# Which queue loads what at the start: group 1's transposed x from GpSimd's DMA queue, both halves of the q and k weights from ScalarE's

## The chip, the cores and the metric

The kernel runs on all 8 cores of one Trainium2 chip, each core on one batch row and with no traffic between cores. The metric is device time in microseconds (us) of the slowest core, as the median of several runs. Each core has five engines that matter here: PE (TensorE: matmuls and transposes into PSUM), DVE (VectorE), ACT (ScalarE), POOL (GpSimd) and SP (SyncE, which only issues DMAs). ACT and POOL can issue DMAs too; each of the three issuers has its own DMA queue, and all three queues are served by the same 16 DMA engines of the core.

## What is computed

A post-LayerNorm layer on x of shape (8, 1024, 256), float32: an attention-like block with running sums, then a feed-forward block with integer weights.

```python
qkv = einsum('btd,ed->bte', rms_norm(x), w_qkv)
q, k, v = split(qkv, 3)
q, k = rms_norm(q), rms_norm(k)
w = exp(k)
kv = cumsum(w * v, axis=1)
w = cumsum(w, axis=1)
y = sigmoid(q) * kv / (w + 1e-06)
u, g = split(einsum('bte,fe->btf', y, w_swiglu), 2)
a = x + einsum('btd,ed->bte', u * silu(g), w_out)
x = layernorm(x + a)
f = (silu(x @ wg.T) * (x @ wu.T)) @ wd.T        # 768 hidden, int32 weights / 127
x = layernorm(x + f)
```

## The kernel before

The 1024 rows of a core are worked in 8 tiles of 128 rows, two tiles to a group, so there are groups 0 to 3. Every float32 operand of a matmul is split into a high and a low float16 part (`_hi`/`_h` and `_lo`/`_l`), and a product is the sum of high x high, high x low and low x high.

The order of work on each engine is written out by hand, as a list of calls at the end of each engine's block; semaphores carry the dependencies, one semaphore for each load. An engine works its list strictly in order, so an operation that waits holds up all that stands behind it.

The part that matters here is the start. These transfers are needed first, all from HBM into SBUF:

- **x0** and **x1**, the first two tiles of x, 128 KB each (`load_first_x`, L238). PE transposes them itself (`first_xT_part`, L294, four transposes of 128x128); ACT takes the squares of each (`x_squares`, L739) and copies the transposed tiles to float16 (`first_xT_hi_part`, L726); DVE makes their low parts (`first_xT_lo_part`, L968).
- **qk0** and **qk1**, the two chunks (128 contraction rows each) of the q and k columns of `w_qkv_t`, 256 KB each, 128 rows of 2 KB, into `qkv_st`. ACT splits the q columns of a chunk (`qk_hi_part`, L714), DVE the k columns (L940), and DVE makes the low part of both (`qk_lo_part`, L944).
- **v**, the v columns of both chunks, 256 KB, 256 rows of 1 KB (L248, then L949 and L953 on DVE).
- **xT1**, the rows of group 1 from an x that the host has already transposed, 256 KB, 256 rows of 1 KB, into `xT_in`. Its high part is a cast on DVE (`xT_hi_part(1)`, L972), its low part L976 on DVE.
- behind these, 256 KB each: the x tiles of groups 1 to 3 (L245), the transposed x of groups 2 and 3 (L241), and then w_swiglu and w_out.

ACT's list at the start is: issue qk0, issue xT1, a table load, squares of tile 0, squares of tile 1, `qk_hi_part(0)`, `first_xT_hi_part(0)`, `first_xT_hi_part(1)`, `qk_hi_part(1)`, squares of the q and k of tile 0 (`qk_squares`, L747 and L749), and so on. DVE's is: `qk_hi_part(0)`, `qk_lo_part(0)`, the low parts of tiles 0 and 1, `qk_hi_part(1)`, `xT_hi_part(1)`, `qk_lo_part(1)`, then v. PE begins with ten matmuls on zeros (`keep_warm`, L287), then the four transposes, one more on zeros, then the q and k product of tiles 0 and 1 (L301, L306, L312). The product of tile 0 is complete with the L312 matmul that needs `qk_lo_part(1)`; it sets `qk_filled`, for which ACT's `qk_squares(0)` waits.

POOL begins with `constants`: the identity matrix for the transposes (`ident`, L1225 and L1227), and constants that scans and powers use later (L1230 to L1232). Its three other DMAs are the loads of the integer weights, which are turned into float16 on the way (`load_gate`, `load_up`, `load_down`, L1237).

Of the kernel before, what the change touches and what calls it, by code (L numbers as in the profile page):

```python
# [28 lines left out]
QK, V = slice(0, 2 * D), slice(2 * D, QKV)  # L29
# [3 lines left out]
WS = 256.0  # L33
# [33 lines left out]
def post_ln_layer_kernel(nc, x, x_t, w_qkv_t, w_swiglu_t, w_out_t, w_gate_t, w_up_t, w_down_t, out):  # L67
# [3 lines left out]
    def by_chunk(w):  # L71
        return w.rearrange("(c p) n -> p c n", p=P)

    ctx = ExitStack()
    with ctx:
        def sb(name, shape, dt=FP32):
            return ctx.enter_context(nc.sbuf_tensor(name, shape, dt))

        def sem(name):
            return ctx.enter_context(nc.semaphore(name))  # L80

        qkv_st = sb("qkv_st", [P, KC, QKV])
        qkv_hi = sb("qkv_hi", [P, KC, QKV], FP16)
# [20 lines left out]
        xT_in = sb("xT_in", [P, KC, SEQ])  # L104
# [56 lines left out]
        def rows(g):  # L161
            return slice(g * GT, (g + 1) * GT)
# [4 lines left out]
        w_in = {n: sem(f"{n}_loaded") for n in ("qk0", "qk1", "v", "swi", "wo", "gate", "up", "down")}  # L167
        first_x_loaded = [sem(f"first_x_loaded{t}") for t in range(TT)]
        xT_loaded = [sem(f"xT_loaded{g}") for g in range(NG)]
# [4 lines left out]
        qk_hi_done = [sem(f"qk_hi_done{c}") for c in range(KC)]  # L174
# [60 lines left out]
        @block.sync  # L235
        def _(sp):
            def load_first_x(t):
                sp.dma_start(x_in[:, t, :], x_tiles[:, t, :]).then_inc(first_x_loaded[t], 16)  # L238

            def load_xT(g):  # L240
                sp.dma_start(xT_in[:, :, rows(g)], by_chunk(x_t)[:, :, rows(g)]).then_inc(xT_loaded[g], 16)  # L241

            def load_x(g):
                tiles = slice(g * TT, (g + 1) * TT)
                sp.dma_start(x_in[:, tiles, :], x_tiles[:, tiles, :]).then_inc(x_loaded[g], 16)  # L245

            def load_qkv(name, c, cols):
                sp.dma_start(qkv_st[:, c, cols], by_chunk(w_qkv_t)[:, c, cols]).then_inc(w_in[name], 16)  # L248

            def load_swiglu():  # L250
                sp.dma_start(swi_st[:, :, :], by_chunk(w_swiglu_t)).then_inc(w_in["swi"], 16)

            def load_out_weights():
                sp.dma_start(wo_st[:, :, :], by_chunk(w_out_t)).then_inc(w_in["wo"], 16)

            load_first_x(0)
            load_first_x(1)
            load_qkv("qk1", slice(1, 2), QK)
            load_qkv("v", slice(0, KC), V)
            load_x(1)  # L260
            load_xT(2)
            load_x(2)
            load_xT(3)
            load_x(3)
            load_swiglu()
            load_out_weights()

            for g in range(LAST - 1):
                tiles = slice(g * TT, (g + 1) * TT)
                sp.wait_ge(out_ready, TT * (g + 1))  # L270
                sp.dma_start(out_tiles[:, tiles, :], s2[:, tiles, :]).then_inc(stored, 16)
            for n in range((LAST - 1) * TT, LAST * TT):
                sp.wait_ge(out_ready, n + 1)
                sp.dma_start(out_tiles[:, n, :], s2[:, n, :]).then_inc(stored, 16)
            n = LAST * TT + 1
            sp.wait_ge(last_out_ready, TT)
            sp.dma_start(out_tiles[:, n, :], s2[:, n, :]).then_inc(stored, 16)
            sp.wait_ge(stored, 16 * (LAST - 1 + 2 * TT))
# [422 lines left out]

        @block.scalar
        def _(act):
            def load_xT(g):

                act.dma_start(xT_in[:, :, rows(g)], by_chunk(x_t)[:, :, rows(g)]).then_inc(xT_loaded[g], 16)

            def load_first_weights():

                act.dma_start(qkv_st[:, 0:1, QK], by_chunk(w_qkv_t)[:, 0:1, QK]).then_inc(w_in["qk0"], 16)  # L710

            def qk_hi_part(c):
                act.wait_ge(w_in[f"qk{c}"], 16)
# [103 lines left out]
            def layer_norm2(g):  # L817

                for n in range(g * TT, (g + 1) * TT):
                    layer_norm2_tile(n)  # L820

            load_first_weights()
            load_xT(1)
            nc.scalar.preload_act_table(ACT.Exp)
            x_squares(0)
            x_squares(1)
# [95 lines left out]
        def _(dve):  # L922
# [3 lines left out]
            def epsilon_records():  # L926
# [3 lines left out]
                nc.vector.memset(st1[:, :, 8:9], D * LN_EPS / 4)  # L930
                nc.vector.memset(st2[:, 0:NT - 1, 8:9], D * LN_EPS)
                nc.vector.memset(st2[:, NT - 1:NT, 8:9], D * LN_EPS * ROWS * ROWS).then_inc(eps_ready, 1)

            def qk_hi_part(c):
                dve.wait_ge(w_in[f"qk{c}"], 16)
                nc.vector.tensor_scalar_mul(qkv_hi[:, c, QK], qkv_st[:, c, QK], WS).then_inc(qk_hi_done[c], 1)

            def qk_hi_part(c):
                dve.wait_ge(w_in[f"qk{c}"], 16)
# [179 lines left out]
            zeros_for_warm_up()  # L1119
            epsilon_records()  # L1120
            qk_hi_part(0)
            qk_lo_part(0)
            first_xT_lo_part(0)
            first_xT_lo_part(1)
            qk_hi_part(1)
            xT_hi_part(1)
            qk_lo_part(1)
# [94 lines left out]
        def _(pool):  # L1222
            def constants():

                nc.gpsimd.memset(ident[:, :], 0.0).then_inc(const_step, 1)  # L1225
                pool.wait_ge(const_step, 1)
                nc.gpsimd.affine_select(out=ident[:, :], in_=ident[:, :], compare_op=ALU.not_equal, fill=1.0, base=0,  # L1227
                                        pattern=[[-1, P]], channel_multiplier=1).then_inc(const_step, 1)
                pool.wait_ge(const_step, 2)
                nc.gpsimd.tensor_scalar(ident_127[:, :], ident[:, :], ROWS, None, ALU.mult).then_inc(const_step, 1)  # L1230
                nc.gpsimd.memset(neg_half[:, :], -0.5)
                nc.gpsimd.memset(ones[:, :], 1.0).then_inc(const_step, 1)  # L1232
                pool.wait_ge(const_step, CONSTS)

            def load_int_weights(name, dst, src):

                pool.dma_start(dst[:, :, :], by_chunk(src)).then_inc(w_in[name], 16)  # L1237

            def load_gate():
                load_int_weights("gate", gate_w, w_gate_t)  # L1240

            def load_up():
                load_int_weights("up", up_w, w_up_t)

            def load_down():
                load_int_weights("down", down_w, w_down_t)
# [5 lines left out]
            def x_epsilons(g):  # L1252

                tiles = slice(g * TT, (g + 1) * TT)
                pool.wait_ge(ssx_ready, TT * (g + 1))
                for i, factor in enumerate((4.0, 1.0)):
                    last = nc.gpsimd.tensor_scalar(eps_qk[:, tiles, i], ssx[:, tiles], RMS_EPS,
                                                   factor * RMS_EPS * WS * WS, ALU.add, ALU.mult)
                last.then_inc(eps_qk_ready, 1)
                nc.gpsimd.tensor_scalar(argx[:, tiles], ssx[:, tiles], RMS_EPS, 4 * WS * WS, ALU.add,  # L1260
                                        ALU.mult).then_inc(argx_ready, 1)
# [62 lines left out]
            def last_rstd2(t):  # L1324
# [3 lines left out]
                nc.gpsimd.tensor_tensor(rstd2[:, n:n + 1], mv2[:, n, 1:2], neg_half[:, 0:1],  # L1328
                                        ALU.pow).then_inc(last_rstd2_ready, 1)

            constants()
            x_epsilons(0)
            rx_power(0)
# [86 lines left out]
```

## Time and profile before

| | us |
|---|---|
| median of 3 runs | 86.56 (86.49 to 86.93) |
| the profiled execution | 86.56 |
| its span on the slowest core (core 2), from the first to the last instruction | 84.6 |
| spans of the eight cores | 82.6 to 84.6 |
| busy share of the span: PE, DVE, ACT, POOL | 91%, 76%, 64%, 62% |
| granted TensorE clock, means of the cores | 0.983 to 1.000 of full speed |

Between the profiled execution's own time and the span of its slowest core lie 2.0 us, outside the first and last instruction. PE is 91% busy over the whole span, but in the first ten microseconds most of its work is the matmuls on zeros, which compute nothing. The DMA engines are nearly always busy from 2 to 14 us, and idle for long stretches afterwards.

### The profile page before, as it was taken

To read this page: it belongs to the slowest core of one execution; us is meant where nothing else is said; L and a number is where in the kernel's file an instruction comes from. 1 tells how busy PE (TensorE), PEld (TensorE's weight loads), DVE (VectorE), ACT (ScalarE), POOL (GpSimd) and SP (SyncE) were. 2 spreads that over 40 slices of the span, in tenths; PEclk is the share of its full clock that TensorE was granted. 3 is DMA by queue.
4 is the path that set the end of the run, shared out by engine and by line. 5 is a ranking of instruction groups with operands and counts; after the bars stand their busy time and mean duration, and the time that the engine had idled before them with its cause. 6 is when DMAs were issued, how large, how long until landed. Compare 5 with 4: busy or idle time off the path is not lost.

```text
span 84.6 us, 1786 instructions; the slowest of 8 cores (82.6 to 84.6 us)
## 1 busy us (share of the span) xinstructions
PE 77.3 (91%) x611; PEld 60.5 (71%) x611; DVE 64.6 (76%) x121; ACT 54.4 (64%) x133; POOL 52.3 (62%) x89
## 2 busy tenths in 40 slices
PE   4999699999999999999999999999999999999600
PEld 1351266674687779987888988889888988888400
DVE  1106846999999999999999998996987087438750
ACT  2633299999899979960399632279551956557630
POOL 5108058799689997851289946681346387079740
PEclk9999999999999999999999999999999999999985
DMA  0978997000190480019000000000000000000474
GB/s 27 264 126 245 373 320 251 5 4 0 13 172 9 43 147 4 0 8 176 10 0 0 8 0 0 0 0 0 0 8 0 0 0 0 0 8 0 152 239 105
DMA packets 5480, 5.74 MB, mean 68 GB/s; under 512 B 352, under 2 KB 4960, under 8 KB 5472
## 3 DMA queue, kind: packets, MB, share of 16 engines
q1 hardware_dynamic: 3584, 3.80, 14.4%
q0 software_dynamic: 1328, 1.18, 9.8%
q10 hardware_dynamic: 560, 0.66, 4.0%
q8 instruction: 5, 0.08, 0.4%
q14 instruction: 3, 0.02, 0.1%
HBM read 5.77 MB, written 1.05 MB: 81 GB/s over the span
## 4 chain that ended last, share of the span: by engine, by line
PE 63%; ACT 11%; DMA 8%; POOL 6%; issue 4%; DVE 2%; SPq 1%; POOLq 1%; ACTq 0%
PE ps L447 25%; PE ps L484 11%; PE ps L384 9%; DMA qkv_st<-w_qkv_t 8%; PE ps L418 6%; PE ps L364 6%; PE ps L338 3%; ACT junk_x L739 3%; ACT junk_qk L747 2%; ACT junk_qk L749 2%; POOL y L1283 2%; POOL xT_l L1250 1%; POOL gate_w L1237 1%; SPq L238 1%; POOL rx L1266 1%
## 5 line engine op out<-in xcount | busy, mean ns | idle before, releaser
L1296 POOL TENSOR_TENSOR h_l<-h,h_h 128x512 f16<-128x512 f32 (+1 forms) x10 | 10.5, 1058 | 7.1 <-ACT h_h L804 7.1
L1008 DVE RECIPROCAL rec<-cum_w 128x256 f32<-128x256 f32 x8 | 13.7, 1727 | 0.0
L1060 DVE SCALAR_TENSOR_TENSOR h<-ps,h 128x512 f32<-128x512 f32 (+1 forms) x13 | 8.1, 637 | 5.4 <-PE ps L447 3.8
L804 ACT CAST h_h<-h 128x512 f16<-128x512 f32 (+1 forms) x13 | 7.5, 581 | 6.2 <-DVE h L1060 6.2
L798 ACT ACTIVATE h<-ps 128x512 f32<-128x512 f32 (+1 forms) x13 | 7.2, 562 | 5.8 <-PE ps L447 5.8
L1283 POOL TENSOR_TENSOR y<-y,rec 128x256 f32<-128x256 f32 x8 | 5.8, 727 | 4.4 <-DVE rec L1008 2.4
L447 PE MATMUL ps<-x1T_h,up_w 128*128 128x256 f16 x48 | 7.4, 273 | 0.0
L447 PE MATMUL ps<-x1T_l,up_w 128*128 128x256 f16 x48 | 7.4, 273 | 0.0
L447 PE MATMUL ps<-x1T_h,gate_w 128*128 128x256 f16 x48 | 7.4, 273 | 0.0
L447 PE MATMUL ps<-x1T_l,gate_w 128*128 128x256 f16 x48 | 7.4, 273 | 0.0
L1291 POOL TENSOR_TENSOR p_l<-pr,p_h 128x512 f16<-128x512 f32 x4 | 4.6, 1154 | 4.1 <-ACT p_h L779 4.1
L484 PE MATMUL ps<-down_w,h_h 128*128 128x256 f16 x44 | 6.4, 273 | 0.0
L484 PE MATMUL ps<-down_w,h_l 128*128 128x256 f16 x44 | 6.3, 273 | 0.0
L287 PE MATMUL ps<-zeros 128*128 128x512 f16 x11 | 5.0, 623 | 1.2 <-DVE zeros L924 1.2
L1287 POOL TENSOR_TENSOR y_l<-y,y_h 128x512 f16<-128x512 f32 x4 | 4.6, 1157 | 1.5 <-ACT y_h L771 1.5
L785 ACT ACTIVATE x_in<-x_in,nmr,rstd 128x256 f32<-128x256 f32 x8 | 4.4, 591 | 1.8 <-POOL nmr L1307 1.8
L447 PEld LDWEIGHTS ps<-x1T_l,up_w 128*128 128x128 f16 x48 | 4.6, 98 | 0.8 <-DVE x1T_l L1053 0.2
L985 DVE SCALAR_TENSOR_TENSOR kv<-ps,rx,wk 128x256 f32<-128x256 f32 x8 | 3.6, 464 | 1.9 <-PE ps L338 1.6
L447 PEld LDWEIGHTS ps<-x1T_l,gate_w 128*128 128x128 f16 x48 | 4.7, 98 | 0.5
L447 PEld LDWEIGHTS ps<-x1T_h,gate_w 128*128 128x128 f16 x48 | 4.7, 98 | 0.5
L447 PEld LDWEIGHTS ps<-x1T_h,up_w 128*128 128x128 f16 x48 | 4.6, 98 | 0.6
L1276 POOL TENSOR_TENSOR rqk<-argqk,neg_half 128x4 f32<-128x4 f32 (+1 forms) x5 | 4.5, 893 | 0.6
(130 smaller groups left out, 214.6 us busy)
## 6 DMA issues: line engine op xcount, KB each, us to landing
x_in<-x SPq DMA_DIRECT2D x3, 256.0 KB, 8.0
qkv_st<-w_qkv_t SPq DMA_DIRECT2D x2, 256.0 KB, 7.2
xT_in<-x_t SPq DMA_DIRECT2D x2, 256.0 KB, 7.7
swi_st<-w_swiglu_t SPq DMA_DIRECT2D x1, 512.0 KB, 6.9
out<-s SPq DMA_DIRECT2D x2, 256.0 KB, 3.0
gate_w<-w_gate_t POOLq DMA_DIRECT2D x1, 384.0 KB, 5.5
up_w<-w_up_t POOLq DMA_DIRECT2D x1, 384.0 KB, 5.2
down_w<-w_down_t POOLq DMA_DIRECT2D x1, 384.0 KB, 6.1
```

The lines of the kernel that those rows point to most:

```text
L287: mm(ps[:, bank, :], zeros[:, 0:P], zeros[:, :], start=True, stop=True)
L364: last = nc.tensor.transpose(halves(bank)[:, c, t * P:(t + 1) * P], src[:, t, c * P:(c + 1) * P], ident[:, :])
L384: last = mm(halves(bank)[:, j, :], w_part[:, c, cols], y_part[:, g, c, :], start=(opens and j == 0 and c == 0), stop=(closes and c == KC - 1),
L418: last = mm(halves(O_BANKS[g])[:, t, :], p_part[:, g, c, t * P:(t + 1) * P], w_part[:, c, :], start=(opens and t == 0 and c == 0), stop=(c ...
L447: last = mm(halves(bank)[:, i, :], w[:, c, cols], x_part[:, g, c, :], start=(opens and i == part.start and c == 0), stop=(closes and c == ...
L484: last = mm(f_tile(g, t), part[:, k, i, t * P:(t + 1) * P], down_w[:, 2 * jp + i, :], start=opens, stop=(i == 1 and k in (F_CLOSED_LOW if ...
L798: nc.scalar.activation(h[:, k % HB, part], halves(GATE_BANKS[q])[:, part], ACT.Silu, scale=DEQ).then_inc(silgate_ready, 1)
L804: nc.scalar.copy(h_h[:, k, part], h[:, k % HB, part]).then_inc(h_hi, 1)
L1008: nc.vector.reciprocal(rec[:, g, c, :], cum_w[:, g, c, :]).then_inc(rec_ready, 1)
L1060: nc.vector.scalar_tensor_tensor(h[:, k % HB, part], halves(UP_BANKS[q])[:, part], DEQ, h[:, k % HB, part], ALU.mult, ALU.mult).then_inc(h ...
L1283: nc.gpsimd.tensor_mul(y[:, g, c], y[:, g, c], rec[:, g, c]).then_inc(y_ready[g], 1)
L1296: nc.gpsimd.tensor_sub(h_l[:, k, part], h[:, k % HB, part], h_h[:, k, part]).then_inc(h_lo_pool, 1)
```

## The change

Three loads change place. xT1 leaves ACT's queue and is the first thing that POOL does, ahead of `constants`. qk1 leaves SP's queue, where it was third behind x0 and x1, and is issued by ACT right behind qk0. SP's queue is one DMA shorter, and v is third there. Nothing else is changed: no wait, no computation, no order on PE or DVE. (The diff also removes a definition in the DVE block that the next one of the same name replaced anyway.) The line numbers of the changed kernel are lower by 1 to 9.

```diff
@@ sync
             load_first_x(0)
             load_first_x(1)
-            load_qkv("qk1", slice(1, 2), QK)
             load_qkv("v", slice(0, KC), V)
@@ scalar
-            def load_xT(g):
-                act.dma_start(xT_in[:, :, rows(g)], by_chunk(x_t)[:, :, rows(g)]).then_inc(xT_loaded[g], 16)
-            def load_first_weights():
-                act.dma_start(qkv_st[:, 0:1, QK], by_chunk(w_qkv_t)[:, 0:1, QK]).then_inc(w_in["qk0"], 16)
+            def load_qk(c):
+                act.dma_start(qkv_st[:, c:c + 1, QK], by_chunk(w_qkv_t)[:, c:c + 1, QK]).then_inc(w_in[f"qk{c}"], 16)
...
-            load_first_weights()
-            load_xT(1)
+            load_qk(0)
+            load_qk(1)
             nc.scalar.preload_act_table(ACT.Exp)
@@ gpsimd
+            def load_xT(g):
+                pool.dma_start(xT_in[:, :, rows(g)], by_chunk(x_t)[:, :, rows(g)]).then_inc(xT_loaded[g], 16)
...
+            load_xT(1)
             constants()
             x_epsilons(0)
```

On ACT, at the head of its list, before (`qkv_st` takes the weights, here qk0; `xT_in` the transposed x, here xT1; L714 and L726 are the casts to float16):

```order
L710 DMA qkv_st<-w_qkv_t 128x512
L706 DMA xT_in<-x_t 128x2x256
L824 ACT_TABLE_LOAD
L739 ACTIVATE junk_x,ssx<-x_in 128x256 x2
L714 ACTIVATE qkv_hi<-qkv_st 128x256
L726 CAST xT_h<-ps 128x2x128 x2
L714 ACTIVATE qkv_hi<-qkv_st 128x256
L747 ACTIVATE junk_qk,ssqk<-ps 128x256
```

and now:

```order
L705 DMA qkv_st<-w_qkv_t 128x512 x2
L819 ACT_TABLE_LOAD
L734 ACTIVATE junk_x,ssx<-x_in 128x256 x2
L709 ACTIVATE qkv_hi<-qkv_st 128x256
L721 CAST xT_h<-ps 128x2x128 x2
L709 ACTIVATE qkv_hi<-qkv_st 128x256
L742 ACTIVATE junk_qk,ssqk<-ps 128x256
```

ACT still issues two DMAs; the second is now qk1.

On POOL, from the end of the program's own start-up to the first work on data, before (`ident` is the identity, `ones` and `neg_half` are the other constants):

```order
L1221 UNCONDITIONAL_BRANCH
L1225 MEMSET ident 128x128
L1227 ISA
L1227 AFFINE_SELECT ident<-ident 128x128
L1230 TENSOR_SCALAR ident<-ident 128x128
L1231 MEMSET neg_half 128x8
L1232 MEMSET ones 128x256
L1257 TENSOR_SCALAR eps_qk<-ssx 128x2 x2
```

and now:

```order
L1212 UNCONDITIONAL_BRANCH
L1228 DMA xT_in<-x_t 128x2x256
L1216 MEMSET ident 128x128
L1218 ISA
L1218 AFFINE_SELECT ident<-ident 128x128
L1221 TENSOR_SCALAR ident<-ident 128x128
L1222 MEMSET neg_half 128x8
L1223 MEMSET ones 128x256
L1252 TENSOR_SCALAR eps_qk<-ssx 128x2 x2
```

The load of xT1 stands ahead of every constant.

## Rows read from the trace of the kernel before

**Rows 1.** Span and mean granted TensorE clock of each core.

```profile
core 0: 82.6 us, clock 0.994
...
core 2: 84.6 us, clock 0.983
...
core 6: 84.2 us, clock 0.986
```

**Rows 2.** Chain of waits, core 2: start us, us, what.

```profile
1.63 7.06 DMA qkv_st<-w_qkv_t
...
8.71 0.42 ACT qkv_hi L714
...
10.42 0.47 ACT junk_qk L747 x2
...
26.52 0.66 PE ps L364 x4
```

**Rows 3.** Windows, core 2: length, each engine's busy us, clock, DMA share, GB/s.

```profile
40.00:55.00 15.00, 15.00 (x138) 13.27 (x137) 14.48 (x24) 7.86 (x14) 10.42 (x13) 1.00 0.02 3
```

**Rows 4.** Timeline, core 2: start us, us, engine, line, operation, idle before and releaser.

```profile
0.73 0.85 SPq L238 DMA_DIRECT2D x_in<-x  x2
...
1.17 0.46 ACTq L706 DMA_DIRECT2D xT_in<-x_t  x1
...
1.63 0.90 SPq L248 DMA_DIRECT2D qkv_st<-w_qkv_t  x2
...
2.10 0.31 POOL L1232 MEMSET ones<- 128x256 f32 x1
...
2.57 0.47 SPq L245 DMA_DIRECT2D x_in<-x  x1
...
5.42 1.06 PE L294 MATMUL ps<-ident,x_in 128*128 128x128 f32 x4
...
5.65 0.42 ACT L739 ACTIVATE junk_x<-x_in 128x256 bf16<-128x256 f32 x1 [1.78 <-DMA x_in<-x]
...
8.71 0.30 DVE L940 TENSOR_SCALAR qkv_hi<-qkv_st 128x256 f16<-128x256 f32 x1 [0.86 <-DMA qkv_st<-w_qkv_t]
8.92 0.42 DVE L972 CAST xT_h<-xT_in 128x512 f16<-128x512 f32 x1
...
9.26 0.69 DVE L944 SCALAR_TENSOR_TENSOR qkv_lo<-qkv_st,qkv_hi 128x512 f16<-128x512 f32 x1
```

**Rows 5.** DMA issues, core 2: count, KB each, median us to landing.

```profile
x_in<-x SPq DMA_DIRECT2D x3, 256.0 KB, 8.0
...
xT_in<-x_t ACTq DMA_DIRECT2D x1, 256.0 KB, 6.9
```

**Rows 6.** The same for the tile qkv_st alone: qk0, qk1 and v.

```profile
DMA to landing us min/median/max: 3.0/7.1/7.3
```

**Rows 7.** Queues, core 2, from 4 to 5 us: q10 is ACT's, q1 SP's.

```profile
q10 hardware_dynamic: 70, 0.07, 60.4%
q1 hardware_dynamic: 14, 0.02, 21.8%
```

**Rows 8.** Timeline, core 0.

```profile
6.87 0.42 ACT L714 ACTIVATE qkv_hi<-qkv_st 128x256 f16<-128x256 f32 x1
...
7.46 0.42 DVE L972 CAST xT_h<-xT_in 128x512 f16<-128x512 f32 x1
...
8.97 0.39 ACT L747 ACTIVATE junk_qk<-ps 128x256 bf16<-128x256 f32 x1 [1.68 <-PE ps L312]
```

**Rows 9.** Timeline, core 2: a DMA that POOL issues.

```profile
20.67 0.94 POOL L1237 DMA_DIRECT2D gate_w<-w_gate_t  x1
```

**Rows 10.** Windows, core 2, columns as in rows 3: first bytes of both kinds of DMA.

```profile
1.75:2.00 0.25, 0.25 (x2) 0.00 (x0) 0.00 (x0) 0.25 (x1) 0.25 (x1) 1.00 0.42 123
...
22.00:23.00 1.00, 1.00 (x9) 0.65 (x7) 1.00 (x3) 0.71 (x4) 0.37 (x1) 1.00 0.00 0
23.00:24.00 1.00, 1.00 (x7) 0.59 (x6) 1.00 (x2) 1.00 (x6) 0.90 (x1) 1.00 0.84 92
```

More of the change, by code:

```diff
@@ L932, in epsilon_records @@
                 nc.vector.memset(st2[:, NT - 1:NT, 8:9], D * LN_EPS * ROWS * ROWS).then_inc(eps_ready, 1)
-            def qk_hi_part(c):
-                dve.wait_ge(w_in[f"qk{c}"], 16)
-                nc.vector.tensor_scalar_mul(qkv_hi[:, c, QK], qkv_st[:, c, QK], WS).then_inc(qk_hi_done[c], 1)
             def qk_hi_part(c):
```

## The prediction

> **What bounds the kernel now.** I read the spans of the cores first, then the chain of waits, then the timeline of the first ten microseconds. The slowest core is core 2 with 84.6 us; core 0, which runs the same program, needs 82.6 [rows 1]. The chain of core 2 begins with the transfer of qk1: issued at 1.63, landed 7.06 us later, at 8.69. Then comes ACT's cast of it at 8.71, and ACT's squares of q and k at 10.42 [rows 2]. Near 26.52 it passes to PE [rows 2], and further on PE is busy without a gap [rows 3]. So the time is made of a start that waits for data, a middle in which ACT, DVE and POOL hand results around, and a dense PE part. A delay at the start should reach the end almost whole, and the two cores show it: core 0 has its cast at 6.87 and its squares at 8.97 [rows 8], 1.84 and 1.45 us earlier than core 2, and ends 2.0 us earlier. I take one for one from the squares to the end.
>
> What ends last in front of the squares is not the cast on ACT alone. PE needs qk1's low part, and on DVE three operations stand in a row: L940 (its k columns) at 8.71, L972 (the cast of xT1) at 8.92, L944 (the low part) at 9.26 [rows 4]. **L972 stands between the two halves of the work on qk1, so the low part waits for both transfers, qk1 and xT1.** Before, xT1 landed at 1.17 + 6.9 = 8.07 [rows 4, 5], ahead of qk1, and cost only its own 0.34 us. That is the place where this change is decided.
>
> **The change part by part.**
>
> *qk1 to ACT's queue.* Its issue moves from SP's third place (1.63) to ACT's second (1.17), 0.46 us earlier [rows 4]. What counts more is what lies ahead of it. Before, xT1 had been issued ahead of qk1, and between 4 and 5 us ACT's queue moved 70 packets and SP's 14 [rows 7]: with x0 and x1 nearly through, those of ACT were xT1's and the few of SP were qk1's. So transfers from SP and ACT go nearly in the order of issue. Now qk1 holds xT1's place. If nothing else shared the engines it would land at 8.07 instead of 8.69, a gain of 0.62 us; ACT could take it then: core 0 casts qk1 at 6.87 with the same list of work ahead of it [rows 8], and core 2's squares of tile 1 at 5.65 [rows 4] leave it time for that work before 8.07. The largest gain that a row shows is core 0's state, 1.84 us.
>
> *xT1 to POOL's queue.* The issue costs POOL what its other loads cost, 0.94 us [rows 9], and `constants`, which ended at 2.41, end near 3.35. The identity stands ahead of the last constant (2.10) and is so ready by about 3.1; PE's transposes start at 5.42 behind the matmuls on zeros [rows 4]. POOL's first work on data waits for the squares of tile 1, which start at 5.65. Both are covered, with over 2 us to spare, so 0; if the issue took 2.3 us longer than that row says, the transposes would start late.
>
> When do its bytes move? The first bytes of SP's and ACT's loads come 1.0 us after the issue began (0.73 [rows 4] to 1.75 [rows 10]). The load that POOL issues at 20.67 [rows 9] moves nothing before 23.0 [rows 10], 2.3 us later. From 0.7 that makes 3.0 us, an estimate from these rows. The Trainium skill ("DMA: Bandwidth & Descriptors", section "Specifications") puts the first byte of a GpSimd DMA at about 1 us; by that it would be 1.7 here, and xT1 would compete with x0 and qk0 already. The rows disagree, and I go by them.
>
> *Three queues at once.* No row of this trace shows POOL's queue against the other two, so I bound it. Sizes: x0 and x1 128 KB each, qk0, qk1, xT1 and v 256 KB each. Before qk1 and xT1 are both there, 128 + 128 + 3 x 256 = 1024 KB have to move, before the change as after it. Near 3.0 us x0 and half of qk0 are in. From there to the end of qk1, SP and ACT have 64 + 128 + 128 = 320 packets left (qk0, x1, qk1; the packets of q and k weights carry 2 KB, those of x 1 KB), and POOL has 256. If POOL gets every second packet, xT1 is through before qk1, and qk1 lands after the same 1024 KB as before: **no gain and no loss.** If it gets every third, qk1 ends after 256 + 512 + 160 = 928 KB, and xT1's last 96 packets go beside 192 of v, up to 1216 KB. In the trace v, the next 256 KB, landed at 2.1 + 7.3 = 9.4 [rows 6], 0.71 us after qk1, or 360 KB per us; 192 KB are then 0.53 us. xT1 would land at 9.2, L972 would start there and not at 8.92, and the low part is 0.3 us later. So the gain on qk1 is paid back at L972 for every share between a third and a half: 0 to +0.3 us. I take +0.05.
>
> *x1 is later.* POOL's packets go beside x1's from 3.0 on. At one packet each that is up to 128 KB, 0.36 us at the same rate. On core 2 x1's squares start at 5.65, and qk1 is awaited until 8.69, 3.04 us later; core 0's work from there to its cast would fit in less than half of that (an estimate), so the wait covers it: 0. On a core that waits for x1 and not for qk1 it costs 0.36, but such cores have up to 2.0 us before they are the slowest [rows 1].
>
> *v and what follows.* SP's queue is one transfer shorter; v and the x tiles are issued about 0.46 us earlier, but the same bytes move. Their readers stand behind L972 or later: 0.
>
> Sum: 86.56 + 0.05, so **86.6 us**. The profiled execution took 86.56, its span 84.6 and 2.0 outside it, and is itself the median of the runs shown. A measurement of this kernel can tell about 0.5%, 0.43 us, from no change.
>
> **The rivals.**
>
> *Rival 1, faster: the third queue adds throughput.* xT1 comes in beside the others at no cost to them, qk1 lands in xT1's old slot. For it: between 4 and 5 us core 2 moved only 84 packets [rows 7] while both queues had work. Against it: the same 16 engines serve all three, and xT1 would have to be there by 8.3 (8.92 less 0.62) from a start 1.3 us later than theirs. It gives -0.62 on core 2, and 85.9 us; 84.7 if every core gets to core 0's state.
>
> *Rival 2, slower: xT1 becomes the late one.* POOL's queue starts 1.3 us after the others and gets less than a third. It decides from the point where xT1 lands after 8.92, the start of L972; everything behind it on DVE, qk1's low part and v, waits. At v's slot (9.4) it costs 0.48, 87.0 us. At the slot of the x tiles of group 1, issued at 2.57 and landing 8.0 later [rows 4, 5], 10.57, it costs 1.65 and gives 88.2. The Trainium skill (the same page, section "Queues, rings and completion order") says that an engine goes round its queues packet by packet; that is the third's share of above, at this rival's edge. By rows 7 SP and ACT did not share evenly, so I give the rule no more than that.
>
> *Rival 3, the change does nothing: neither order nor queue matters,* since the cores take turns at the memory and the late landing is that of the slowest DMA engine, whichever transfer it carries. 86.56. I count it with my forecast, as the time can't tell them apart.
>
> **How the numbers follow.** Forecast with rival 3: 0.38, 86.6, its own range 86.2 to 87.0. Rival 1: 0.28. Rival 2: 0.34; I put it above rival 1 because DVE needs the later of two transfers and one core of eight is enough to set the time. The range takes in -0.75 (a little past rival 1's price) and +1.0 (v's slot and a third of the way to the last bound): 85.8 to 87.6. Faster by over 0.5% 0.28, within 0.38, slower 0.34.
>
> **What the next profile would show.** POOL's DMA at 0.7 for 0.9 us, its first packets near 3.0; ident ready by 3.1; transposes at 5.42 still. qk1's cast on ACT at 8.1 to 8.7 on the slowest core and no later. On DVE the idle time moves from L940 to L972: if L972 names the DMA of xT1 as what it waited for, the trade has happened; if it starts before 8.9 on every core and names nothing, rival 1 is right; after 9.3, rival 2. Wrong altogether would be a longer POOL issue, or a core whose squares of q and k move and whose end does not.

## The result and the profile after

| | before | changed |
|---|---|---|
| median of 20 runs each, us | 86.70 (86.28 to 97.04) | 87.27 (86.73 to 89.21) |
| ratio of the times, 95% interval | | **1.0067** (1.0050 to 1.0084) |
| the profiled execution, us | 86.56 | 87.26 |
| its slowest core | core 2, 84.6 | core 3, 85.4 |

The change makes the kernel slower, by 0.67% or 0.57 us. In some executions of either kernel the cores of one die, or of both, show a lower granted clock and the time is longer (97.04 is such a one); the ratios here and below leave these out. Before, the fastest core needed 82.6 us and the slowest 84.6 [rows 1]; now they lie closer together and higher, from 84.5 to 85.4:

```profile
core 3: 85.4 us, clock 0.993
core 4: 84.5 us, clock 0.990
```

Its chain of waits on core 3 (start us, us, what) answers to [rows 2]:

```profile
1.26 7.93 DMA xT_in<-x_t
9.63 0.61 DVE qkv_lo L935
11.98 1.31 PE ps L337 x12
```

It begins with another transfer: xT1 in place of qk1. From it the chain goes to qk1's low part on DVE, which does not read xT1 at all. The timeline of the same core (start us, us, engine, line, operation, idle time before and what ended it) shows how that comes about:

```profile
0.74 0.89 ACTq L705 DMA_DIRECT2D qkv_st<-w_qkv_t  x2
...
1.26 0.92 POOL L1228 DMA_DIRECT2D xT_in<-x_t  x1 [0.82 <-POOLq L1409]
...
3.58 0.30 POOL L1223 MEMSET ones<- 128x256 f32 x1
...
6.41 0.42 ACT L734 ACTIVATE junk_x<-x_in 128x256 bf16<-128x256 f32 x1 [2.37 <-DMA x_in<-x]
...
6.83 0.40 ACT L709 ACTIVATE qkv_hi<-qkv_st 128x256 f16<-128x256 f32 x1
7.13 0.62 ACT L721 CAST xT_h<-ps 128x256 f16<-128x256 f32 x2
7.65 0.42 ACT L709 ACTIVATE qkv_hi<-qkv_st 128x256 f16<-128x256 f32 x1
...
8.53 0.28 DVE L931 TENSOR_SCALAR qkv_hi<-qkv_st 128x256 f16<-128x256 f32 x1
9.21 0.43 DVE L963 CAST xT_h<-xT_in 128x512 f16<-128x512 f32 x1 [0.40 <-DMA xT_in<-x_t]
9.55 0.68 DVE L935 SCALAR_TENSOR_TENSOR qkv_lo<-qkv_st,qkv_hi 128x512 f16<-128x512 f32 x1
10.15 0.42 DVE L940 TENSOR_SCALAR qkv_hi<-qkv_st 128x512 f16<-128x512 f32 x1
...
10.72 0.39 ACT L742 ACTIVATE junk_qk<-ps 128x256 bf16<-128x256 f32 x1 [2.65 <-PE ps L311]
```

Three things are to be seen here, beside [rows 4].

- **xT1 is late.** DVE had ended the k columns of qk1 (L931, 8.53) and stood idle for 0.40 us until xT1 was there. Before, the same cast (L972) followed L940 without a wait.
- **qk1 is early, and nobody notices.** ACT's second cast of the weights (L709 at 7.65) waited for nothing; before, on core 2, it had waited for qk1 [rows 2]. But ACT worked up to it without a gap from 6.41, where the squares of tile 1 had waited 2.37 us for x1. So x1 has taken the place of qk1 as what ACT waits for.
- **POOL's DMA begins at 1.26 and not at 0.7**, behind 0.82 us in which POOL waited for its own sequencer.

xT1 landed 7.9 us after its issue; from ACT's queue it had taken 6.9 on core 2 [rows 5]. Most of that time its bytes did not move at all. The queues of core 3 in the stretches from 4 to 5 and from 5 to 6 us (packets, MB, share of the 16 engines; q0 is POOL's queue, q1 SP's, q10 ACT's) show no packet of POOL's in the first one and 10 in the second:

```profile
q10 hardware_dynamic: 45, 0.08, 38.3%
q1 hardware_dynamic: 44, 0.04, 30.9%
...
q10 hardware_dynamic: 41, 0.07, 26.7%
q0 software_dynamic: 10, 0.04, 23.6%
```

Its first packet is at 5.6 on this core and between 4.9 and 6.0 on all eight: 3.6 to 4.7 us after the issue began.

The other cores agree. The two starts that matter, read from the eight timelines before (b) and after (a); "waited" is DVE's idle time that ended with the landing of xT1:

| core | 0 | 1 | 2 | 3 | 4 | 5 | 6 | 7 | mean |
|---|---|---|---|---|---|---|---|---|---|
| xT1's cast on DVE, b | 7.46 | 8.15 | 8.92 | 7.75 | 8.36 | 8.79 | 9.04 | 7.79 | 8.28 |
| the same, a | 8.33 | 9.38 | 8.78 | 9.21 | 8.26 | 9.49 | 8.43 | 9.68 | 8.95 |
| waited, a | 0 | 0.72 | 0.62 | 0.40 | 0.86 | 0.57 | 0 | 1.21 | 0.55 |
| first squares of q and k, b | 8.97 | 9.65 | 10.42 | 9.26 | 9.85 | 10.29 | 10.54 | 9.30 | 9.78 |
| the same, a | 9.87 | 10.89 | 10.29 | 10.72 | 9.77 | 11.01 | 9.93 | 11.18 | 10.46 |

The cast is 0.66 us later in the mean and the squares 0.67. The latest squares of any core go from 10.54 (core 6) to 11.18 (core 7), +0.64, and the time by +0.57. These two are not the cores with the longest spans (2 and 3). Up to the last matmul the delay is the same on every core: it starts 68.93 to 69.00 us after the squares on all eight cores of both traces. What comes behind it takes 4.7 to 5.8 us, differently from core to core: core 7's last matmul starts at 80.17 and its span is 84.9, core 3's at 79.70 with 85.4.

### The profile page after: what moved, and what is told of

Its sections match the earlier page's. It is cut to its first block, busy times and chain, and to the rows that moved or that the text cites. A ratio compares the mean times of both kernels' runs of the same rounds, so it can differ in the third digit from the quotient of the medians.

```text
span 85.4 us, 1786 instructions; the slowest of 8 cores (84.5 to 85.4 us)
## 1 busy us (share of the span) xinstructions
PE 77.1 (90%) x611; PEld 60.2 (71%) x611; DVE 64.5 (76%) x121; ACT 54.2 (64%) x133; POOL 53.1 (62%) x90
## 4 chain that ended last, share of the span: by engine, by line
PE 81%; DMA 9%; DVE 3%; issue 1%; POOL 1%; POOLq 1%
PE ps L446 25%; PE ps L383 13%; PE ps L483 11%; DMA xT_in<-x_t 9%; PE ps L363 9%; PE ps L417 6%; PE ps L337 6%; PE ps L323 3%; PE ps L325 3%; PE ps L321 3%; PE ps L311 1%; DVE qkv_lo L935 1%; POOL rstd L1323 1%; DVE s L1107 1%; POOLq L75 1%
## 5 line engine op out<-in xcount | busy, mean ns | idle before, releaser
L734 ACT ACTIVATE junk_x<-x_in 128x256 bf16<-128x256 f32 x8 | 3.3, 411 | 3.0 <-DMA x_in<-x 3.0
```

## The experiments

The starts below are means over the eight timelines of each profiled execution, in us; x1 stands for ACT's squares of tile 1, which begin 0.02 to 0.03 after x1 has landed; kv is DVE's first product behind the scores of k and v. Each ratio is against the kernel before, run beside it on the same chip, with its 95% interval. The starts are each from a single execution, and not all from one chip: the kernel before took 86.65 us beside the first group (xT1 from SP; only xT1 to POOL; before, low part first), 87.05 beside "changed, low part first", "changed, again" and "SP's later loads held back", and 87.75 beside the other three. The two rows of the changed kernel differ by up to 0.28 us at x1 and at qk1's two casts and by 0.07 or 0.08 from xT1's cast on; smaller differences between rows say little.

| kernel | x1 | qk1's cast, ACT | k cast, DVE | xT1's cast | v's cast | squares of q, k | kv | ratio |
|---|---|---|---|---|---|---|---|---|
| before | 5.38 | 7.86 | 8.07 | 8.28 | 9.22 | 9.78 | 12.39 | 1 |
| changed | 5.99 | 7.26 | 8.11 | 8.95 | 9.89 | 10.46 | 13.06 | 1.0067 |
| xT1 from SP, third | 5.99 | 7.25 | 8.11 | 8.41 | 9.35 | 9.92 | 12.53 | 0.9988 (0.9959 to 1.0017) |
| before, only xT1 to POOL | 4.85 | 8.17 | 8.30 | 8.57 | 9.52 | 10.10 | 12.89 | 1.0027 (0.9990 to 1.0064) |
| before, low part first | 5.40 | 8.06 | 8.14 | 9.17 | 9.51 | 9.74 | 12.63 | 1.0013 (0.9983 to 1.0044) |
| changed, low part first | 5.71 | 6.97 | 7.83 | 9.15 | 9.49 | 9.36 | 12.46 | 1.0020 (0.9989 to 1.0052) |
| changed, again | 5.71 | 7.04 | 7.83 | 8.87 | 9.81 | 10.38 | 12.99 | 1.0074 (1.0033 to 1.0114) |
| constants ahead of xT1's load | 5.92 | 7.23 | 8.04 | 12.38 | 13.33 | 14.02 | 17.89 | 1.0575 (1.0445 to 1.0704) |
| xT1 from SP, qk1 in two halves | 5.38 | 7.87 | 8.18 | 8.43 | 9.38 | 9.94 | 12.54 | 1.0004 (0.9928 to 1.0081) |
| xT1 from SP, its cast on ACT | 5.83 | 7.08 | 7.96 | 8.12 | 9.32 | 9.50 | 12.58 | 1.0037 (0.9966 to 1.0108) |
| SP's later loads held back | 5.94 | 7.17 | 8.06 | 8.32 | 9.26 | 9.83 | 12.52 | 1.0186 (1.0132 to 1.0239) |

### The changed kernel without POOL's queue

```diff
@@ sync
             load_first_x(1)
+            load_xT(1)
             load_qkv("v", slice(0, KC), V)
@@ gpsimd
-            load_xT(1)
             constants()
```

> The changed kernel with xT1 taken off POOL and put third on SP's queue, in qk1's old place; qk1 stays on ACT's. Theory A (xT1 comes late because POOL's queue delivers it late, and DVE's cast of it holds up qk1's low part): xT1 lands before 8.3 us, the cast waits no more than 0.2 us, ACT's first squares of q and k come at 9.7 to 9.9 on the mean of the cores (after: 10.46, before: 9.79); ratio to before 0.995 to 1.002. Theory B (the loss is x1's: qk1 beside it on ACT's queue brings x1 0.6 us later, and ACT and DVE stand behind it): x1's squares stay at 6.0 on the mean, and the ratio stays at 1.005 to 1.009.

Measured: 86.63 us, ratio 0.9988. **The whole loss is gone with POOL's queue**, though qk1 is still on ACT's. On core 3 DVE's row runs without a wait:

```profile
8.63 0.28 DVE L932 TENSOR_SCALAR qkv_hi<-qkv_st 128x256 f16<-128x256 f32 x1
8.83 0.42 DVE L964 CAST xT_h<-xT_in 128x512 f16<-128x512 f32 x1
9.17 0.68 DVE L936 SCALAR_TENSOR_TENSOR qkv_lo<-qkv_st,qkv_hi 128x512 f16<-128x512 f32 x1
```

One core of eight still waited for xT1 (core 6, 0.74 us). What did not come is a gain. qk1 is cast on ACT 0.6 us earlier than before, and the k columns on DVE at 8.11 against 8.07: x1 is 0.6 us later, and that eats the gain. x1 lands at 5.97 with POOL's load and without it, so the late x1 is not the work of POOL's packets, to which the prediction had put it.

### One part alone: only xT1 moves to POOL's queue

```diff
@@ scalar (before)
             load_first_weights()
-            load_xT(1)
@@ gpsimd
+            load_xT(1)
             constants()
```

> The kernel before with only xT1 moved to POOL; qk1 stays third on SP's queue. Theory A: xT1 lands at 8.2 to 9.7 as in the changed kernel and DVE waits for it; ratio 1.004 to 1.010. Theory B: x1 lands as before (5.4 on the mean) or earlier, nothing ahead of it is larger, and the ratio is 0.995 to 1.002.

Measured: 87.22 us, ratio 1.0027: less than the 1.004 to 1.010 of the late xT1, with an interval that reaches from no change into it, so the time alone decides nothing. (One core of the profiled execution, core 1, ran 86.2 us and the execution 88.04, so its spans are not used; without that core the squares are at 9.91 and kv at 12.52.) The timelines say more. Core 7 and core 4:

```profile
8.50 0.29 DVE L939 TENSOR_SCALAR qkv_hi<-qkv_st 128x256 f16<-128x256 f32 x1 [1.15 <-DMA qkv_st<-w_qkv_t]
9.28 0.43 DVE L971 CAST xT_h<-xT_in 128x512 f16<-128x512 f32 x1 [0.48 <-DMA xT_in<-x_t]
```

```profile
4.44 0.42 ACT L739 ACTIVATE junk_x<-x_in 128x256 bf16<-128x256 f32 x1 [0.41 <-DMA x_in<-x]
...
9.13 0.42 ACT L714 ACTIVATE qkv_hi<-qkv_st 128x256 f16<-128x256 f32 x1 [2.47 <-DMA qkv_st<-w_qkv_t]
```

xT1 landed at 8.12 in the mean, 1.1 us later than before and 0.8 earlier than in the changed kernel; its first packets, too, came 0.8 us earlier than there (4.2 to 5.2, 4.76 in the mean, against 5.57). With qk1 left on SP's queue DVE waits for qk1 first, and only core 7 for xT1 behind it. And x1 came in at 4.82, 0.5 us **earlier** than before, with only qk0 left on ACT's queue.

### The order on DVE: qk1's low part ahead of xT1's cast

The same exchange in the kernel before and in the changed one.

```diff
             qk_hi_part(1)
-            xT_hi_part(1)
             qk_lo_part(1)
+            xT_hi_part(1)
             v_hi_part()
```

> The control for the exchange on DVE: the kernel before with the low part of qk1 ahead of the cast of xT1. Both theories: the low part starts 0.34 us earlier on every core, the first squares at 9.45 on the mean; ratio 0.995 to 0.998 if that reaches the end, 1.000 if v, which is now later on DVE by nothing, or the rest of the start takes it back.

> The changed kernel with two calls exchanged on DVE: the low part of qk1 ahead of the cast of xT1. The loads are as changed. Theory A: qk1's low part no longer waits for xT1; it starts at 8.3 on the mean instead of 9.3, the first squares of q and k at 9.5 to 9.8; 0.7 us less than changed, ratio to before 0.995 to 1.001, unless the cast of xT1, now later, holds up v. Theory B: only the cast's own 0.34 us goes, ratio 1.002 to 1.005.

In each of the seven runs of the second, two to six of the eight cores had a granted clock near 0.83, so its 98.03 us are compared with nothing, and it was run again on another chip beside the changed kernel itself:

> The changed kernel with qk1's low part ahead of xT1's cast on DVE, once more, since no undisturbed time came of the first. By now theory A says: first squares at 9.3 to 9.5 on the mean as seen, but v's high part stands behind xT1's cast still and starts near 9.3, and from there it is 3.1 us to the first product of w and v, as in every kernel so far; so the end is that of the kernel before: ratio 0.998 to 1.004. If the squares alone set the end, 0.993 to 0.997.

> The changed kernel as it is, beside the two others on one chip: ratio 1.005 to 1.009 as measured first.

Measured: the kernel before with the exchange 86.85 us, 1.0013, where a gain had been expected: a miss. The changed kernel with it 87.22, 1.0020, beside 87.81, 1.0074 for the changed one. So in the changed kernel the exchange takes back some 0.6 us, which shows once more that the wait for xT1 is the loss. But it does so in another way than expected. Core 5 of the changed kernel with the exchange:

```profile
8.54 0.69 DVE L935 SCALAR_TENSOR_TENSOR qkv_lo<-qkv_st,qkv_hi 128x512 f16<-128x512 f32 x1
9.41 0.43 DVE L963 CAST xT_h<-xT_in 128x512 f16<-128x512 f32 x1 [0.19 <-DMA xT_in<-x_t]
9.76 0.42 DVE L940 TENSOR_SCALAR qkv_hi<-qkv_st 128x512 f16<-128x512 f32 x1
...
12.87 0.48 DVE L976 SCALAR_TENSOR_TENSOR kv<-ps,rx,wk 128x256 f32<-128x256 f32 x1 [1.50 <-ACT wk L761]
```

The squares of q and k start 1.0 us earlier in the mean than in the changed kernel (9.36 against 10.38), and kv only 0.5 (12.46 against 12.99). In the kernel before, counted from DVE's k cast, the exchange brings the squares forward by 0.11 us (1.60 instead of 1.71) and not by 0.34: the low part reads the q columns too, and on six cores it now waits 0.15 us for ACT's cast of them (L714). And kv comes 0.17 us later (4.49 instead of 4.32 behind the k cast). The chain of waits says why. Core 4 of the kernel before, without the exchange and with it:

```profile
11.41 0.40 ACT junk_x L739 x2
11.81 0.44 ACT wk L766
```

```profile
11.22 0.53 POOL argqk L1273
11.83 0.71 POOL rqk L1276
12.56 0.47 ACT wk L766
```

In the old order ACT comes to wk (the exponential of k) without having to wait. With the exchange it waits 0.26 to 0.36 us for POOL's rqk on all eight cores. The squares are earlier there, but POOL's sum in front of rqk (L1273) takes 0.49 to 0.60 us instead of 0.19 or 0.20, since it now falls beside DVE's low part of v, and it ends less than 0.1 us behind it on all eight:

```profile
11.01 0.69 DVE L953 SCALAR_TENSOR_TENSOR qkv_lo<-qkv_st,qkv_hi 128x512 f16<-128x512 f32 x1
11.22 0.53 POOL L1273 TENSOR_TENSOR argqk<-ssqk,eps_qk 128x2 f32<-128x2 f32 x1 [2.83 <-ACT junk_qk L749]
```

That DVE's work holds up POOL's is read from these times; no run took them apart. In the changed kernel with the exchange kv waits for wk in this way on four cores (0, 1, 4 and 5). On the other four it waits for the product of v on PE, which stands behind the one that needs xT1's low part (L967). Core 3's chain:

```profile
10.71 0.61 DVE xT_l L967
11.37 0.39 PE ps L325
11.76 1.31 PE ps L337 x12
```

Both ways lead through the work that DVE does behind qk1's. kv starts 3.0 to 3.2 us after v's cast in seven of the eleven rows of the table and 3.3 to 3.4 in three (in one of them only through its disturbed core 1); the row with the constants ahead, 4.6, is taken up below. From the squares it is, in the same ten, 2.6 to 2.8 us in the ones with the old order and 2.9 to 3.1 in those with the new. And the end goes with kv: in the kernel before with the exchange the mean start of the last matmul is 79.02 instead of 78.73, which is 0.22 later behind the k cast, where kv is 0.17 later and the squares are 0.11 earlier. That is why it gained nothing. So what sets the end is **how late DVE is through with xT1 and v**, and xT1's cast stands ahead of that in either order.

### xT1's load with the engines idle, and issued later

The first kernel makes SP and ACT wait for xT1 before they load anything; the second moves POOL's issue behind the constants.

```diff
@@ sync
+            sp.wait_ge(xT_loaded[1], 16)
             load_first_x(0)
@@ scalar
+            act.wait_ge(xT_loaded[1], 16)
             load_qk(0)
```

> The changed kernel, with SP's and ACT's first loads made to wait until xT1 has landed, so that POOL's DMA runs on idle engines. It is a measurement of that DMA by itself; all the rest starts late. Theory A1 (POOL's DMA always takes some 4 us to its first packet at the start of a program): first packet 3.6 to 4.7 us after the issue, as in the changed kernel. Theory A2 (it takes the 2.3 us of the later loads, and the rest was the traffic of the other two queues): first packet 2.1 to 2.6 us after the issue, landed within 4.5.

```diff
@@ gpsimd
-            load_xT(1)
             constants()
+            load_xT(1)
             x_epsilons(0)
```

> The changed kernel with POOL's constants ahead of the load of xT1, so that the same DMA is issued 1.2 to 1.8 us later. Theory A: xT1 lands later by about as much, 9.9 to 10.6 us on the mean, every core's DVE waits for it at the cast, ratio to before 1.012 to 1.025. Theory B (x1 sets the loss): nothing changes for x1, ratio 1.004 to 1.009.

Measured, alone: the issue is where it was, and from 2.75 to 3.00 us the first three packets move on core 4, none before; then 63 of some 4 KB in the next microsecond (queues in the two stretches, and the issue with its time to landing):

```profile
1.25 0.92 POOL L1230 DMA_DIRECT2D xT_in<-x_t  x1 [0.82 <-POOLq L1411]
```

```profile
q0 software_dynamic: 3, 0.01, 14.6%
...
q0 software_dynamic: 63, 0.22, 71.7%
...
xT_in<-x_t POOLq DMA_DIRECT2D x1, 256.0 KB, 3.6
```

First packets at 2.85 to 3.14 on the eight cores, 1.6 to 1.9 us after the issue, and landed at 4.5 to 4.8. So POOL's queue itself is not slow: **beside the loads of the other two queues it needs 2.7 us more to the first packet (5.57 against 2.91 in the mean), and from there to the landing 3.4 us instead of 1.7.** DVE's work, which is also missing here, is not what holds back the first packet: in the changed kernel DVE has nothing to do from 1.21 to 3.9 us at the earliest, and by 3.14 all eight cores had their first packet here. In the longer transfer the other queues and DVE's work from some 6 us on were not separated.

Measured, issued later: 92.58 us. The issue begins 1.46 us later, and xT1 lands 3.4 us later (12.36 against 8.92 in the mean); first packets at 7.6 to 9.0. Core 3:

```profile
2.72 0.95 POOL L1228 DMA_DIRECT2D xT_in<-x_t  x1 [0.31 <-POOL ones L1223]
```

```profile
13.17 0.43 DVE L963 CAST xT_h<-xT_in 128x512 f16<-128x512 f32 x1 [5.16 <-DMA xT_in<-x_t]
```

The delay of the squares is 3.56 us against the changed kernel (14.02 less 10.46), that of kv 4.83 (17.89 less 13.06), and the mean span grows from 84.8 to 89.2, 4.4 us. What comes on top arises between squares and kv: on core 3, PE did next to nothing from 9 to 14 us, and its granted clock was 0.50, the lower of its two levels (1.2 and 2.4 GHz), from 12 to 18 us (columns as in [rows 3]):

```profile
12.00:18.00 6.00, 3.75 (x11) 1.63 (x12) 2.57 (x5) 2.66 (x12) 1.72 (x4) 0.50 0.37 124
```

kv starts 4.55 us after the squares there. On cores 0 and 7, whose clock stayed at 1.00, it is 2.61 as in the changed kernel.

### What makes x1 late: qk1 in packets of 1 KB

xT1 is on SP's queue, so POOL is out of it; qk1 stays on ACT's, as two loads of half the columns each, with rows of 1 KB rather than 2.

```diff
@@ scalar
             load_qk(0)
-            load_qk(1)
+            load_qk1_half(Q)
+            load_qk1_half(K)
@@ sync
             load_first_x(1)
+            load_xT(1)
```

> The kernel without POOL's load (qk1 second on ACT's queue, xT1 third on SP's), with qk1 loaded as two DMAs of its q and its k columns, so that its rows are 1 KB like x1's and not 2 KB. Theory C (the engines take the queues packet by packet, so a neighbour with 2 KB packets takes twice the time from x1): x1 lands at 5.3 to 5.5 on the mean instead of 5.97, as beside xT1; qk1 lands 0.3 to 0.6 later, at 7.0 to 7.3; first squares at 9.4 to 9.8, ratio 0.993 to 0.999. Theory D (the order of issue decides, the packets' size does not): x1 stays at 5.9 to 6.1 and the ratio at 0.997 to 1.001.

Measured: x1 landed at 5.35. Together with the others that makes a series of x1's landings by what stands on ACT's queue behind qk0:

| behind qk0 on ACT's queue | x1 landed, mean of the cores |
|---|---|
| nothing (only xT1 moved, to POOL) | 4.82 |
| xT1, packets of 1 KB (before; before, low part first) | 5.36, 5.38 |
| qk1, packets of 1 KB | 5.35 |
| qk1, packets of 2 KB (xT1 from SP; with its cast on ACT) | 5.97, 5.81 |
| qk1, packets of 2 KB (changed; again; low part first; constants first; SP's later loads held back) | 5.97, 5.69, 5.68, 5.89, 5.91 |

The neighbour costs x1 0.53 to 0.56 us with packets of 1 KB and 0.86 to 1.15, 1.02 in the mean, with packets of 2 KB; for the first row there is only one trace. This is what comes of engines that take the queues of SP and ACT in turn, packet by packet: the queue with the larger packets then gets the larger share of the bytes. The queues of core 3 above show it directly, 45 packets against 44 from 4 to 5 us, and 0.08 MB against 0.04. The Trainium skill has this rule ("DMA: Bandwidth & Descriptors", section "Queues, rings and completion order": an engine goes round its queues at the granularity of a packet), and these landings agree with it. The prediction had read the opposite out of [rows 7]. One microsecond earlier, from 3 to 4 us, the same core of the kernel before shows turns as well:

```profile
q10 hardware_dynamic: 131, 0.15, 64.4%
q1 hardware_dynamic: 127, 0.12, 45.3%
```

For POOL's queue the packets do not come in turns. Core 3 of the changed kernel, from 7 to 8 us:

```profile
q0 software_dynamic: 26, 0.08, 51.0%
q1 hardware_dynamic: 156, 0.15, 43.4%
```

The time did not improve (1.0004, a wide interval): the early x1 is paid for with a qk1 whose second half is cast at 7.87. Core 2 of this kernel shows both:

```profile
4.48 0.42 ACT L739 ACTIVATE junk_x<-x_in 128x256 bf16<-128x256 f32 x1 [0.32 <-DMA x_in<-x]
...
7.36 0.42 ACT L714 ACTIVATE qkv_hi<-qkv_st 128x256 f16<-128x256 f32 x1 [1.53 <-DMA qkv_st<-w_qkv_t]
```

### Is there a better kernel in it: xT1's cast off DVE

```diff
@@ scalar (xT1 on SP's queue, third)
             qk_hi_part(1)
+            xT_hi_part(1)
             qk_squares(0)
@@ vector
             qk_hi_part(1)
-            xT_hi_part(1)
             qk_lo_part(1)
             v_hi_part()
-            xT_lo_part(1)
             v_lo_part()
@@ gpsimd
             rx_power(0)
+            xT_lo_part(1)
```

> The kernel without POOL's load, with DVE relieved: xT1's cast goes to ACT, behind its cast of qk1, where ACT waits 2.4 us for the first squares; xT1's low part goes to POOL, which waits there too. If the start is set by DVE's row of work behind qk1 (0.34 us for the cast and 0.6 for the low part of it), the first squares come 0.34 us earlier and the first product of w and v 0.3 to 0.9 us earlier; ratio 0.990 to 0.996. If the loads set it, ratio 0.997 to 1.001.

Measured: 88.11 us, 1.0037 with an interval that holds 1. The squares start 0.42 us earlier than with the same loads and the cast on DVE (9.50 against 9.92), kv does not (12.58 against 12.53). Here too ACT waits for POOL's rqk ahead of wk, 0.30 to 0.97 us on all eight cores, and POOL's sum in front of it (L1268) takes 0.33 to 0.71 us on seven. DVE now arrives at v before v's data on five cores of eight. Core 5:

```profile
9.22 1.14 DVE L942 TENSOR_SCALAR qkv_hi<-qkv_st 128x512 f16<-128x512 f32 x1 [0.16 <-DMA qkv_st<-w_qkv_t]
...
12.58 0.48 DVE L978 SCALAR_TENSOR_TENSOR kv<-ps,rx,wk 128x256 f32<-128x256 f32 x1 [1.49 <-ACT wk L762]
```

On this core v's cast also took 1.14 us instead of 0.42, with POOL's xT_lo_part running beside it from 8.89, and on seven of the eight it took 0.98 to 1.41; why was not tried. No kernel of this study measurably beats the one before.

### Which traffic holds up POOL's queue

```diff
@@ sync (changed)
             load_qkv("v", slice(0, KC), V)
+            sp.wait_ge(xT_loaded[1], 16)
             load_x(1)
```

> The changed kernel, with SP made to wait until xT1 has landed before it issues what stands behind v (the x tiles of group 1 and all that follows). x0, x1, qk0, qk1 and v are issued as before. Theory F (POOL's transfer is held back by how much is queued at the engines, moving or not): first packet of xT1 at 3.0 to 4.0 us, landed at 6.5 to 7.5 on the mean, DVE does not wait for it. Theory G (it is held back by what moves at the time, that is by x0, x1, qk0, qk1 and v): first packet at 4.9 to 6.0 as in the changed kernel, landed at 8 to 9 on the mean. Time: the later loads come up to 6 us later, so the ratio to before may be 1.00 to 1.03 by either; the trace of the first 10 us decides.

Measured: POOL's first packets come at 5.2 to 5.9, as in the changed kernel, so the loads behind v are not what holds them up. What is left is x0, x1, qk0, qk1 and v. Where qk1 was third on SP's queue and not second on ACT's, they came at 4.2 to 5.2. xT1 landed at 8.25, 0.7 us earlier; once its packets move, the later loads do take room. kv comes at 12.52 instead of 13.06, and still the kernel is slower, 1.0186, since the loads held back are now late. SP issues the first of them at 7.98, and on core 6 ACT waits 2.08 us for x:

```profile
7.98 0.38 SPq L245 DMA_DIRECT2D x_in<-x  x1
```

```profile
15.36 0.42 ACT L735 ACTIVATE junk_x<-x_in 128x256 bf16<-128x256 f32 x1 [2.08 <-DMA x_in<-x]
```

## Why the prediction was right or wrong

87.27 lies in the range of 85.8 to 87.6, but the likeliest case, no measurable change, did not happen; rival 2 did, to which the prediction had given 0.34. The upper end of the range was added up too high: v's slot and a third of the way to the last bound make 0.48 + 0.39 = 0.87 and not 1.0, which gives 87.4; 87.27 lies below that too.

- **Right: the place.** The prediction put the decision at xT1's cast between the two halves of DVE's work on qk1, and named the sign by which rival 2 would be known: the cast names xT1's DMA and starts after 9.3. It names it on six cores and starts at 9.38, 9.49 and 9.68 on three. Taking POOL out alone brings the time back, which shows it.
- **Wrong, and the step that carried the error: "from 0.7 that makes 3.0 us" for xT1's first packet.** Both terms were off. The issue began at 1.26, since POOL is not ready for a DMA when it is ready for a memset; and the 2.3 us came from a load that POOL issued at 20.67, with the engines idle [rows 9, 10]. xT1's load with the engines idle takes 1.6 to 1.9 us to its first packet, but beside the other two queues 3.6 to 4.7. The shares between a third and a half were worked out from 3.0 us, where POOL's queue was not yet moving anything, and from 256 packets, where the trace has 64 of 4 KB. So +0.05 became +0.66 at the cast.
- **Wrong: "transfers from SP and ACT go nearly in the order of issue".** The 70 packets against 14 of [rows 7] were read as priority for what was issued first. The series of x1's landings speaks for turns, packet by packet; this leaves those rows unexplained, and they were from one core in one microsecond in which both queues moved little. x1 was not "nearly through" in it, either: on that core the squares that wait for it start at 5.65 [rows 4].
- **Wrong: the cover of x1.** The prediction let POOL's packets delay it, by up to 0.36 us, and found cover for that until qk1 landed. It is 0.61 us later in the mean, with qk1's packets of 2 KB on the neighbouring queue (0.33 in the second trace of the changed kernel), and the cover is gone because qk1 itself came 1.1 us earlier (6.75 against 7.84 in the mean). With x1 late, DVE's k cast stands at 8.11 against 8.07 before. The gain of up to 0.62 us counted on qk1 was more than there in the landing, and nothing was left of it in the time.
- **The price of rival 2** was +0.48 at v's slot, 87.0. The latest cast of any core came 0.64 us later (9.04 to 9.68) and the time rose by 0.57. The mechanism was right, its size somewhat short.
- **Right in this change, but not for the reason given: one for one from the squares to the end.** The mean start of the last matmul goes from 78.73 to 79.44, +0.71, beside +0.67 at the squares. The two cores on which the prediction rested it don't show it by their spans: their squares are 1.45 us apart and their last matmuls 1.46 (77.90 and 79.36), and the rest of the 2.0 us lies behind the last matmul. And it isn't the squares that carry the delay: the exchanged order on DVE moved them by 1.0 us and kv by 0.5. It is DVE's row of work behind qk1, on which squares and kv both hang in the old order.
- **Right: POOL's constants are covered.** The issue took 0.92 us. It began later than forecast, so `ones` starts at 3.58 and the identity is ready at about 3.6, not 3.1; on core 3 the transposes start at 5.42 all the same, and the second pair, at 6.43, waited for x1 and not for POOL.
- **Right in size: the 2.0 us outside the span** were 1.86 (87.26 less 85.4).

## What to carry to other kernels

Before a load is moved to another queue, look at what its new and its old neighbours carry: the transfer that gets a neighbour with larger packets can be late by it, as x1 was here, and a gain on one landing counts only where the chain ahead of its reader is not already waiting for another. A queue's first packet must be costed from a row with the same traffic beside it; where there is none, the range has to reach past the idle figure by microseconds for GpSimd's. And follow the delay to what it finally sets (here the end of DVE's work on xT1 and v), not to the first operation that seems to need it.

## What was not expected of the hardware

- GpSimd's DMA queue moved its first packet 1.6 to 1.9 us after the issue with the engines idle, 3.6 to 4.7 beside the first loads of SP and ACT (3.2 to 4.7 in the second trace of the changed kernel), and 4.8 to 6.3 when it was issued 1.46 us later. Holding back all loads behind v changed nothing in it; with qk1 on SP's queue and not on ACT's it was 2.9 to 4.0. Which of the first five loads holds it up, and by what, stays open: from 4 to 5 us the engines of core 3 had room (q10 38.3%, q1 30.9%), so it isn't that they were all busy. In the late issue DVE was at work too when the first packets came.
- The 256 rows of 1 KB of xT1 went as 64 packets of 4 KB from GpSimd's queue.
- GpSimd's first DMA began at 1.25 or 1.26 us in every kernel that put it first, where its first memset could begin at 0.72.
- With ScalarE's queue it is not the volume alone but also the packet size of the neighbour that delayed x1: the same 256 KB of qk1 cost 0.53 us in packets of 1 KB and 0.86 to 1.15 in packets of 2 KB.
- An addition on GpSimd of 128 rows by 2 numbers (L1273) took 0.19 or 0.20 us, and 0.49 to 0.60 when it fell beside VectorE's low part of v.
